# Group stage of a vision block: a cubic and a Newton round for the reciprocal roots, key halves rounded ahead of query halves, one comparison for the ranks of three tiles

### Which function is being tuned?

```python
# second attention: queries and keys are divided by their length
def _normalize(t, eps=1e-12):
    n = jnp.linalg.norm(t, axis=-1, keepdims=True)
    return t / jnp.maximum(n, eps)
attn = jnp.einsum('nhld,nhmd->nhlm', _normalize(q), _normalize(k))
...
# layer norms ahead of the second attention and of the experts
return (x - m) / jnp.sqrt(v + eps)
...
# the gate: two of four groups of experts, then two experts among those
sg = s.reshape(T, G, E // G)
group_scores = jnp.sum(jax.lax.top_k(sg, 2)[0], axis=-1)
_, gidx = jax.lax.top_k(group_scores, TOPK_GROUPS)
...
_, idx = jax.lax.top_k(s, K)
```

### What was edited?

The reciprocal root took a guess and three Newton rounds of three instructions each, and now takes the guess, a cubic round of four instructions and a Newton round of three. ScalarE rounds each tile's key half first and its query half second; the waits of VectorE and GpSimd are exchanged to match. The gate's comparisons, which ran tile by tile, are made for three tiles in one instruction. The image stage has its own copy of the root and is not changed.

```diff
                 for u in range(GT):
                     act.wait_ge(s_qkn2, g * GT + (u + 1))
-                    for side, rows in enumerate((slice(0, 2), slice(0, 4, 2))):
+                    for side, rows in ((1, slice(0, 4, 2)), (0, slice(0, 2))):
                         heads = slice(side * H, side * H + H)
                         ...
             def low_k(g):
-                    pool.wait_ge(s_hi2, g * (2 * GT) + (2 * u + 2))
+                    pool.wait_ge(s_hi2, g * (2 * GT) + (2 * u + 1))
...
             def rsqrt(y, v, w):
                 link(dve.tensor_scalar(y.bitcast(I32), v.bitcast(I32), -0.5, RSQRT_GUESS, ALU.mult, ALU.add))
-                for _ in range(NEWTON):
-                    link(dve.scalar_tensor_tensor(out=w, in0=y, scalar=-0.5, in1=y, op0=ALU.mult, op1=ALU.mult))
-                    link(dve.tensor_tensor(w, w, v, ALU.mult))
-                    link(dve.scalar_tensor_tensor(out=y, in0=w, scalar=1.5, in1=y, op0=ALU.add, op1=ALU.mult))
+                link(dve.tensor_tensor(w, y, y, ALU.mult))
+                link(dve.tensor_tensor(w, w, v, ALU.mult))
+                link(dve.scalar_tensor_tensor(out=w, in0=w, scalar=-10.0 / 3.0, in1=w, op0=ALU.add, op1=ALU.mult))
+                link(dve.scalar_tensor_tensor(out=y, in0=w, scalar=5.0, in1=y, op0=ALU.add, op1=ALU.mult))
+                link(dve.scalar_tensor_tensor(out=w, in0=y, scalar=-27.0 / 1024.0, in1=y, op0=ALU.mult, op1=ALU.mult))
+                link(dve.tensor_tensor(w, w, v, ALU.mult))
+                link(dve.scalar_tensor_tensor(out=y, in0=w, scalar=9.0 / 16.0, in1=y, op0=ALU.add, op1=ALU.mult))
...
             def low_q(g):
-                    dve.wait_ge(s_hi2, g * (2 * GT) + (2 * u + 1))
+                    dve.wait_ge(s_hi2, g * (2 * GT) + (2 * u + 2))
...
             def ranks(values, tri, n):
-                for r in range(GT):
-                    other = values[:, r, :][:, None, :].broadcast_to([T, n, n])
-                    own = values[:, r, :][:, :, None].broadcast_to([T, n, n])
-                    dve.tensor_tensor(cmp[:, r, :, :], other, own, ALU.is_gt)
-                    last = dve.tensor_tensor(eq[:, r, :, :], other, own, ALU.is_equal)
-                link(last)
-                for r in range(GT):
-                    last = dve.tensor_tensor(eq[:, r, :, :], eq[:, r, :, :], tri, ALU.mult)
-                link(last)
+                other = values[:, :, None, :].broadcast_to([T, GT, n, n])
+                own = values[:, :, :, None].broadcast_to([T, GT, n, n])
+                dve.tensor_tensor(cmp, other, own, ALU.is_gt)
+                link(dve.tensor_tensor(eq, other, own, ALU.is_equal))
+                link(dve.tensor_tensor(eq, eq, tri[:, None, :, :].broadcast_to([T, GT, n, n]), ALU.mult))
```

More of the change, by code:

```diff
@@ L2240 @@
 FIRST_STEPS = IMAGES * STEPS_OF_AN_IMAGE
-STEPS_OF_FIRST_GROUP = 68
-STEPS_OF_A_GROUP = 66
+STEPS_OF_FIRST_GROUP = 58
+STEPS_OF_A_GROUP = 60
 def kernel(**inputs):
```

### What does the profiler show before the change?

The page is one execution under the profiler, slowest core; times in us unless marked ns, Lnnn a source line. Parts: engine busy times, 40 slices in busy tenths (PEclk is TensorE's granted clock), DMA queues, the critical chain, the costliest instruction groups (busy, mean ns, idle before and its releaser), DMA issues.

```text
span 3689.9 us, 85391 instructions
## 1 busy us (share of the span) xinstructions
PE 3106.6 (84%) x28231; PEld 2638.6 (72%) x28232; DVE 2490.0 (67%) x8314; ACT 1963.7 (53%) x5023; POOL 825.8 (22%) x803
## 2 busy tenths in 40 slices
PE   6798998998988989986888888888888888599994
PEld 5677777777777777774677677767666667488884
DVE  4666666666666666664777777777777777566662
ACT  2455555555555555554555555555555555266663
POOL 1100000000000000001122222222222222278785
PEclk8999999999999999997888888888888888699997
DMA  2111010010110110100101110000000010266667
GB/s 68 44 33 33 25 33 29 29 33 25 33 33 25 33 33 25 33 20 11 37 27 32 33 30 27 27 27 27 27 27 27 27 27 27 60 104 102 100 103 151
DMA packets 138873, 151.47 MB, mean 41 GB/s; under 512 B 19633, under 2 KB 122049, under 8 KB 138472
## 3 DMA queue, kind: packets, MB, share of 16 engines
q1 hardware_dynamic: 96664, 106.97, 10.7%
q0 software_dynamic: 40608, 40.93, 7.1%
q10 hardware_dynamic: 1392, 0.94, 0.1%
HBM read 85.03 MB, written 73.47 MB: 43 GB/s over the span
## 4 chain that ended last, share of the span: by engine, by line
PE 53%; DVE 28%; issue 9%; ACT 7%; SPq 1%; DVEq 1%; POOL 0%; DMA 0%; POOLq 0%; ACTq 0%
PE bank L603 7%; PE bank L1112 6%; DVE row_max L1796 5%; PE bank L823 4%; PE bank L701 3%; PE bank L983 3%; PE bank L707 3%; PE bank L629 3%; ACT work_r L1204 2%; PE bank L883 2%; PE bank L1131 2%; DVE work_r L1924 2%; PE bank L888 2%; PE bank L690 2%; PE bank L826 2%
## 5 line engine op out<-in xcount | busy, mean ns | idle before, releaser
L1222 ACT ACTIVATE work<-bank 99x396 f32<-99x396 f32 x768 | 347.0, 501 | 540.5 <-PE bank L707 539.5
L1796 DVE TENSOR_REDUCE row_max<-bank 99x2 bf16<-99x396 f32 x768 | 401.0, 563 | 112.3 <-PE bank L690 107.2
L1559 POOL TENSOR_TENSOR work_r<-work,work_r 99x384 fp32r<-99x384 f32 x128 | 110.0, 876 | 1462.8 <-ACT work_r L1204 1462.8
L1653 POOL DMA_INDIRECT acc<-work x216 | 337.6, 1563 | 110.5 <-ACT work L1502 56.3
L701 PE MATMUL bank<-work_r 128*99 128x396 f32 x768 | 318.2, 414 | 39.6 <-DVE row_max L1796 29.6
L690 PE MATMUL bank<-work_r 128*99 128x198 f32 x1536 | 262.4, 280 | 88.2 <-DVE row_max L1796 82.3
L848 PE MATMUL bank<-ident_sb,work_r 128*128 128x128 f32 x1188 | 237.6, 377 | 117.7 <-POOL work_r L1595 117.7
L848 PEld LDWEIGHTS bank<-ident_sb,work_r 128*128 128x128 f32 x1188 | 206.4, 201 | 150.9 <-ACT work_r L1319 104.4
L707 PEld LDWEIGHTS bank<-neg_ident,row_max 99*99 99x99 bf16 x3072 | 266.3, 127 | 42.7
L1355 ACT ACTIVATE work<-bank 64x256 f32<-64x256 f32 x594 | 227.3, 383 | 110.2 <-PE bank L900 98.6
L603 PE MATMUL bank<-work 128*99 128x192 f32 x1536 | 282.4, 335 | 1.2 <-ACT work L1180 1.2
(11 more groups left out here) (239 smaller groups left out, 7637.7 us busy)
## 6 DMA issues: line engine op xcount, KB each, us to landing
work<-in_x SPq DMA_DIRECT2D x64, 588.0 KB
work<-slots SPq DMA_DIRECT2D x216, 97.0 KB, 2.2
h_dram<-work SPq DMA_DIRECT2D x64, 148.5 KB
acc<-work SPq DMA_DIRECT2D x198, 48.0 KB
out<-acc SPq DMA_DIRECT2D x4, 2376.0 KB, 20.3
work<-h_dram SPq DMA_DIRECT2D x195, 48.0 KB, 2.2
acc<-work POOLq DMA_INDIRECT x216, 3.6
slots<-work,slot_i POOLq DMA_INDIRECT x198
```

Source lines behind the costliest of these rows:

```text
L1222: act.activation(probs[:, pair_slot(u, p), b, :], bank[4 + b][0:B, 0:2 * SEQ], ACT.Exp)\
L1653: pool.indirect_dma_start(acc[:, :], bass.IndirectOffsetOnAxis(ap=xs[:, r, b, ROW - 1:ROW].bitcast(U32), axis=0), y_x[:, r, b, :], None, c ...
L1796: dve.tensor_reduce(row_max[:, u, b, 2 * p:2 * p + 2], bank[2 + b][0:B, 0:2 * SEQ].rearrange("p (e s) -> p e s", e=2), AX.X, ALU.max).then ...
```

### How fast was the old version?

| | |
|---|---|
| median of 3 runs | 3694.24 us (3690.85 to 3696.44) |
| profiled execution: its own time, and its span | 3691.72 us, 3689.9 us |
| busy over the span: TensorE, VectorE, ScalarE, GpSimd | 84%, 67%, 53%, 22% |
| busy in 1900 to 3300 us, within the group stage: the same | 82%, 75%, 56%, 26% |
| granted TensorE clock in that stretch | 0.86 |

### What happened to the run time?

New time over old: 0.9868, so faster.

| | before | after |
|---|---|---|
| median | 3692.55 us (3685.54 to 3696.44, 4 runs) | 3642.79 us (3640.42 to 3645.73, 4 runs) |
| profiled execution, span | 3689.9 us | 3640.8 us |
| 1900 to 3300 us: granted TensorE clock | 0.86 | 0.89 |

The ratio is 0.9868, with a 95% interval of 0.9851 to 0.9885: the change took 49.8 us, about twice what was forecast.

A forecast was written before the change was run, and what follows sets the result against it. A group-stage loop of about 42 us a turn, through VectorE then TensorE, sets the end. 0.53 + 0.4 + 0.05 - 0.2 = 0.8 us, times 32, plus perhaps 1 us: 3694 - 26 = 3668 us, between 3650 and 3685.

The forecast's parts named there:

- Two of ten linked instructions on the chain: Reciprocal root in VectorE's part of the turn: two instructions fewer save 0.53 us in head scaling, 0.4 us in experts' layer norm.
- The third root: Root of the next group's layer norm, before the shared expert's last tile: on the chain by name only, 0 to 0.1 us.
- The ranks off the chain: VectorE's gate comparisons before the division: six instructions fewer each, about 1.8 us a turn, only lengthening idle time waiting for TensorE.
- The order, charged with 0.2 us a turn: Low query halves on VectorE: GpSimd starts some 0.45 us earlier and overlaps the first too, costing 0.2 us a turn.
- A time that is the sum of chain terms: Group stage: 0.8 us saved a turn, times 32 turns of about 42 us, gives about 25 us.
- Transposes that start earlier: Alternative on the fast side: earlier transposes, with the next group's layer norm root counting in full, would bring 3650 us.

### Why was the prediction too small?

The forecast was 3668 us, between 3650 and 3685; the changed kernel took 3642.8 us. The direction held, the size and the range didn't.

Two terms are used here. Each turn of the group stage is cut at the start of the gate's maximum and at the end of the head norms. The TensorE part runs from the first to the second (shared expert, scores, values, projections), the VectorE part from the second to the next gate's maximum (head scaling, low halves, residual, the experts' layer norm). TensorE's granted clock stands at one of two levels, 0.50 or 1.00 of full speed; stretches at 0.50 are called low-clock stretches.

The main cause of the measured outcome is where TensorE's low-clock stretches fall. Of the 49.1 us between the two profiled spans, 40.6 us come from the TensorE part of the 31 full turns (23.98 to 22.67 us on average), whose own shortest length, 21.6 us, is the same before and after. In all traces of this case, a TensorE part without low-clock time took 21.6 to 22.0 us and one with it 23.1 us or more. The change took no work out of that part's shortest length; it shortened the VectorE part by 0.16 us (20.46 to 20.30 us, 4.9 us in all), and with it more TensorE parts ran undisturbed: 16 of 31 in place of 12, and only three took 26.3 us in place of 13. That a longer VectorE part is enough to bring the slow TensorE parts back was shown by delay. With the new roots alone the kernel took 3603.7 us, and 25 of 31 TensorE parts took 21.6 to 22.0 us; with 1.07 us a turn of multiplications that nobody reads behind the head scaling, it took 3688.9 us, 85 us more for some 34 us of instructions, and only 11 of 31 did. What length gives what share of slow turns was not worked out, and wasn't tried beyond these kernels; so that this change landed on a good length is luck, as far as the runs show.

Step by step:

- **Two of ten linked instructions on the chain, 0.53 us in the head scaling and 0.4 us in the experts' layer norm.** Right, and exact: the head scaling went from 3.13 to 2.60 us, and the stretch from the residual to the end of the layer norm's root from 6.15 to 5.76 us.
- **The third root, of the next group's layer norm, worth 0 to 0.1 us.** Right: it lies in the TensorE part, and that takes 21.64 us with the old root and with the new.
- **The ranks off the chain.** Right. Alone they left every part of the turn as long as it was, 20.46 and 21.6 us, and VectorE's wait before the division rose from 85.2 to 101.1 us. Their size was too high, though: 1.8 us of VectorE was expected and 0.8 us went, as instructions that don't wait for one another overlap, which durations added up don't show. Their small gain (3683.4 us alone, ratio 0.9962 to 0.9994) was in the share of slow turns, 11 of 26.3 us in place of 13.
- **The order, charged with 0.2 us a turn.** The mechanism was right, the size wrong by four: 0.83 us a turn (4.46 to 5.29 us from unit scaling to residual). The shortest low query half used to take 0.55 us; now all three take 1.2 to 1.37 us, as GpSimd begins 0.43 us earlier, ahead of VectorE's first and no longer behind it. Their mean rose from 1052 to 1311 ns, and three times that difference is 0.78 us. The sum of instructions was thus 0.15 us a turn, some 5 us in all, and not 25 us.
- **A time that is the sum of chain terms, times 32 turns of about 42 us.** This is the step that failed, and it hid the failure of the last: the clock's share, 40.6 us, was in no term. The rows to see it stood in the trace of the kernel before, where turns of the same instructions took 42.1 and 46.7 us. The forecast's turn of about 42 us is the shortest one; their mean was 44.4 us. The two misses work against each other: with the order at its measured size the sum would have given about 5 us, a tenth of what came.
- **Transposes that start earlier, the way down to 3650 us.** Not what happened: the order alone lengthened the VectorE part by 0.82 us, left the shortest TensorE part at 21.6 us, and cost 24 us.

Kernels with parts of the change make the same point. Put alone on the kernel before, the order costs 24 us; put on the new roots and ranks, it costs 42.6 us. The roots alone gain 86.6 us and the ranks 6.9 us. The times don't add up to the 49.8 us of the whole (86.6 + 6.9 - 24 is 69), while the VectorE parts do add up to within 0.05 us.

The Trainium skill, "TensorE: Matmul & The Clock Gate", Part 1, says that the clock has two levels, 1.2 and 2.4 GHz, set by how busy TensorE has lately been, and that the moment of a change isn't tied to the kernel's start, so that the same kernel varies. The traces agree on the levels and the variation: whole stretches stand at 0.50 or 1.00, and executions of the changed kernel without its new order lay between 3590 and 3613 us, at a mean granted clock of 0.938 and 0.932. On what goes before a fall they agree in part: two falls came with TensorE idle for 1.3 and 2.9 us, a third after 3.3 us in which it was at work for 2.67 us. The Trainium skill, "SBUF — State Buffer", "Who interferes with whom", says that a two-input VectorE instruction on SBUF contends with GpSimd's reads, and that the loser blocks. The low halves fit it: 547 ns where VectorE had started first, 1194 to 1371 ns where GpSimd had. So does the residual, of whose two inputs one is a PSUM bank: it took 342 ns in the kernel before, beside GpSimd's last subtraction, and 343 ns in the changed kernel, after it.

### What carries over to other kernels?

Before a saving is priced, cut the trace into turns and look whether turns with the same instructions have the same length. Where they differ by the granted clock, price the saving in the part that the clock doesn't touch, and give the rest a range as wide as the spread of the turns: here 4.6 us a turn, against 0.15 us of instructions. A step that is slower alone is worth taking out even when the whole change is faster; here the whole change took 3642.8 us and the change without its new order 3600.2 us.

### What was not expected of the hardware?

- Filling TensorE's idle time can cost. Ten 128x128 products a turn that nobody reads, put where TensorE had sat idle for 2.9 us, made the kernel 2.8% slower (3683.8 to 3789.0 us). Low-clock time moved from the part where VectorE is the limit (4.8 us a turn in place of 6.8 to 8.8) to the part where TensorE is (8.8 us in nearly every turn).
- Turn lengths lock to a pattern. With the idle-time products the last 26 turns all took 47.8 us; with the order alone 44.4 to 44.5 us came three times running, and then 47.6 us, over most of the stage.
- The sizes of the TensorE part fit work at half speed, but for one case. 3.4 us of low clock within it made 23.2 of 21.6 us, 5.9 to 6.0 us made 24.8 us, and 8.3 to 8.6 us made 26.3 us. In the changed kernel 1.84 us of it, the end of a stretch that began ahead of the part, made 23.2 us too, which is 1.5 us more. The counts of TensorE's instructions say that it entered the part late: such a part holds 196 of them against 190 in one of 21.6 us, and the VectorE part ahead of it 151 against 158. The parts of 26.3 us are late too (196 to 199). What these few products cost wasn't worked out.
